# Four stacked graph layers on one core: rows turned by VectorE blocks and DMA moves, and one block around a batch norm

## The chip, the cores and the metric

The kernel runs as one program on one core of a Trainium2 chip. The core has TensorE (matrix products into eight PSUM banks of 128 x 512 fp32), VectorE, ScalarE, GpSimd and SyncE, which here only issues DMAs. The metric is the device time of one execution in microseconds; a kernel's time is the median over its runs. The profile comes from one further execution, whose own time is given beside its span.

## The reference, cut to what matters

16 graphs of 512 nodes with 128 features pass four graph layers, each behind a LayerNorm with ReLU and with its input added back. One matrix `adj` serves all.

```python
h = relu(layernorm(x)); x = x + gnn0(h, adj)   # A_hat h, W1, batch norm, ReLU, W2, batch norm
h = relu(layernorm(x)); x = x + gnn1(h, adj)   # two graph convolutions, then LSTMs over 1..4 nodes
h = relu(layernorm(x)); x = x + gnn2(h, adj)   # eight Euler steps of a graph diffusion
h = relu(layernorm(x)); x = x + gnn3(h, adj)   # three convolutions with adj*adj: 128 -> 256 -> 512 -> 128
```

All products are made to nearly fp32 accuracy: each operand is split into a high and a low part in a fast rounded type, and three products (high x high, low x high, high x low) are summed in a bank.

## The kernel before, in words

Everything stays in SBUF: `X`, 16 batches of four tiles of 128 nodes by 128 features, nodes on partitions. The kernel is a chain of stages; a barrier over all engines stands between two stages (line 86 in the profile). In a stage each engine has its own instruction list, and semaphores order them. Batches run in pairs (index s = 0, 1 within pair q) and, where four batches share a product, in groups of four (`quad`).

A split takes two engines: ScalarE writes the high part from the bank (functions ending in `_hi`), VectorE subtracts it from the bank and writes the low part (`_lo`). LayerNorm takes VectorE (`ln_stats`, `ln_rstd`), ScalarE (`ln_std`, `ln_apply`, which writes `XN`) and GpSimd (`ln_split`, which writes the high and low parts `HN`). `aggregate` is 12 matmuls: four tiles, three products each.

Around the second batch norm of the first layer there are two stages. In the first, TensorE makes one tile of P squared (a matrix for the third layer), then the product with W2 per batch (line 709); VectorE copies each result with its bias (`out2`, line 692) and takes the statistics of the copy (line 694). In the second, VectorE aggregates the statistics (line 779), ScalarE takes the root (line 727), and groups of four batches pass ScalarE (`normed`, line 734), four TensorE transposes per batch (line 773) and VectorE's addition to `X` (line 794), with three more tiles of P squared between them (line 761). The LayerNorm of the first pair of the second layer stands there too. The second layer's stage begins with the LayerNorm of its second pair and with `agg1` of both batches of the first; its first product with a weight is `wg0` (line 851).

The third layer replaces eight Euler steps by three aggregates: `y` (line 1468) turns the four tiles of `XN` on TensorE into one bank and multiplies `HN` with P transposed and P squared transposed into two more; ScalarE and VectorE split the three (`y_hi` line 1554, `y_lo` line 1681). `w` (lines 1487 to 1489) makes four tiles from them, nine matmuls each, into two banks in turn; VectorE adds a bias from the bank (`w_out`, line 1687), which frees it. Four batches then go through P cubed twice (`apply_cube`). TensorE's order in a group is

```python
w(2g,0)  y(2g+1,0)  w(2g,1)  y(2g+1,1)  w(2g+1,0)  w(2g+1,1)  y(2g+2,0)  cube  y(2g+2,1)  cube
```

The fourth layer makes per batch U1 (aggregate), H1, U2, H2 and S3 (`s3`, W3 times H2). S3 comes out with features on partitions: ScalarE copies it (`s3_copy`, line 1923), TensorE turns it (`turn`, line 1851), ScalarE and VectorE split it (`s3_hi` line 1927, `s3_lo` line 1994), and after each second pair the four batches' sum with the matrix is made, added to `X` (line 2022) and stored by SyncE (line 2043). `h1` waits for the low part of the S3 before it, which frees the bank that the turn used.

## Time and profile before

| | |
|---|---|
| time, median of 3 runs | 1177.75 us (1176.68 to 1178.69) |
| the profiled execution: time, span | 1179.69 us, 1177.9 us |
| TensorE busy | 1146.8 us, 97% of the span |
| TensorE weight loads | 943.2 us, 80% |
| VectorE busy | 655.2 us, 56% |
| ScalarE busy | 564.9 us, 48% |
| GpSimd busy | 411.7 us, 35% |
| granted TensorE clock, mean | 0.991 of full speed |

A row of a timeline gives start and length in us, the engine, the line, the operation with its tiles (written<-read) and, in brackets, the idle time of the engine before it with what ended it. Matmuls are pipelined: a row's length reaches into the next one, and the distance of two starts is what an instruction takes of TensorE's queue. A chain row gives start and length of one piece of the chain of work that ended last.

### The profile page before, as it was taken

The numbers are of one execution on the slowest core, as the hardware profiler recorded it, in microseconds if no ns is written. First come the engines' busy times: TensorE is split into PE (matmuls) and PEld (weight loads), VectorE is DVE, ScalarE is ACT, GpSimd is POOL, SyncE is SP. The second block draws the span as 40 slices with busy tenths as digits, with TensorE's granted clock in tenths as the row PEclk, the third lists the DMA queues.
The fourth block names the chain that finished last, engine by engine and source line by source line (L and its number), as shares of the span: only waits on it lengthen the run. The fifth ranks groups of instructions, "written<-read, shape, count | busy, mean of one in ns | idle before, by whom it ended". The sixth has DMA issues, their size and how long they took to land. (4 is left out here: it accounts for less than half of the span.)

```text
span 1177.9 us, 15872 instructions
## 1 busy us (share of the span) xinstructions
PE 1146.8 (97%) x5372; PEld 943.2 (80%) x5372; DVE 655.2 (56%) x1491; ACT 564.9 (48%) x1041; POOL 411.7 (35%) x439
## 2 busy tenths in 40 slices
PE   8999899999999999998999999999999999999998
PEld 7784478887877778785988989888788888888886
DVE  5867767764566777776654535545443443443332
ACT  5778545546877666665322212312344244243231
POOL 3763122287848997505620122214301001010000
PEclk8999989999999999999999999999999999999999
DMA  8000000000000000001000000000000100100001
GB/s 340 1 1 1 0 1 1 0 1 1 1 0 1 1 1 2 1 1 36 1 1 0 0 0 0 0 1 32 1 1 1 36 0 0 36 0 9 28 1 36
DMA packets 11957, 16.80 MB, mean 14 GB/s; under 512 B 769, under 2 KB 9730, under 8 KB 11010
## 3 DMA queue, kind: packets, MB, share of 16 engines
q1 hardware_dynamic: 11618, 15.99, 3.9%
q8 instruction: 29, 0.48, 0.2%
q10 hardware_dynamic: 288, 0.16, 0.1%
q14 instruction: 22, 0.18, 0.1%
HBM read 11.95 MB, written 4.19 MB: 14 GB/s over the span
## 5 line engine op out<-in xcount | busy, mean ns | idle before, releaser
L186 POOL CAST HN_hi<-XN 128x512 fp32r<-128x512 f32 x62 | 38.0, 613 | 523.3 <-ACT XN L178 384.8
L1273 ACT ACTIVATE bank<-bank,lstm_bias 128x512 f32<-128x512 f32 (+2 forms) x164 | 105.6, 646 | 39.3 <-PE bank L58 38.3
L178 ACT ACTIVATE XN<-X,shift,rstd 128x128 f32 (+1 forms) x256 | 104.9, 483 | 6.3 <-DVE shift L170 6.0
L188 POOL TENSOR_TENSOR HN_lo<-XN,HN_hi 128x512 fp32r<-128x512 f32 x62 | 80.7, 1301 | 5.0
L56 PE MATMUL bank<-lstm_x_hi,WihT_hi 128*128 128x512 f32 (+2 forms) x190 | 75.1, 395 | 2.3 <-DVE lstm_hs_lo L1327 1.7
L1157 POOL TENSOR_TENSOR lstm_x_lo<-H,lstm_x_hi 128x512 fp32r<-128x512 f32 (+2 forms) x55 | 75.2, 1367 | 4.5
L58 PE MATMUL bank<-lstm_x_hi,WihT_lo 128*128 128x512 f32 (+2 forms) x190 | 73.2, 385 | 0.0
L57 PE MATMUL bank<-lstm_x_lo,WihT_hi 128*128 128x512 f32 (+2 forms) x190 | 72.8, 383 | 0.0
L1989 DVE SCALAR_TENSOR_TENSOR H_lo<-bank,H_hi 128x512 fp32r<-128x512 f32 x64 | 44.3, 692 | 42.9 <-ACT H_hi L1919 42.9
L1687 DVE TENSOR_TENSOR H<-bank,bias_w 128x384 f32<-128x384 f32 x64 | 35.7, 558 | 53.6 <-PE bank L1489 53.6
L1558 ACT ACTIVATE Z_hi<-H 128x512 fp32r<-128x512 f32 x16 | 10.1, 632 | 109.2 <-DVE H L1687 109.2
L1919 ACT ACTIVATE H_hi<-bank 128x512 fp32r<-128x512 f32 x64 | 38.3, 598 | 40.3 <-PE bank L58 39.7
L1155 POOL CAST lstm_x_hi<-H 128x512 fp32r<-128x512 f32 (+2 forms) x55 | 43.6, 793 | 39.8 <-PE bank L58 33.1
L1278 ACT ACTIVATE lstm_tanh<-lstm_cell 128x512 f32<-128x512 f32 (+2 forms) x66 | 40.7, 617 | 33.5 <-DVE lstm_cell L1314 20.3
L1487 PE MATMUL bank<-Ms_hi,Y_hi 128*128 128x384 f32 x160 | 54.0, 337 | 0.0
L1489 PE MATMUL bank<-Ms_hi,Y_lo 128*128 128x384 f32 x160 | 53.9, 337 | 0.0
L148 DVE BATCH_NORM_STATS2 stats<-X 128x6 f32 (+1 forms) x256 | 52.4, 277 | 0.9 <-PEq L86 0.7
L56 PE MATMUL bank<-Z_hi,P3T_hi 128*128 128x512 f32 x128 | 50.2, 392 | 0.5 <-DVE Z_lo L1692 0.5
L57 PE MATMUL bank<-WqT_lo,GH_hi 128*128 128x512 f32 x128 | 50.3, 393 | 0.0
L1488 PE MATMUL bank<-Ms_lo,Y_hi 128*128 128x384 f32 (+1 forms) x160 | 50.2, 314 | 0.0
L58 PE MATMUL bank<-WqT_hi,GH_lo 128*128 128x512 f32 x128 | 50.1, 392 | 0.0
L58 PE MATMUL bank<-Z_hi,P3T_lo 128*128 128x512 f32 x128 | 50.0, 391 | 0.0
(320 smaller groups left out, 3356.9 us busy)
## 6 DMA issues: line engine op xcount, KB each, us to landing
out_dram<-X SPq DMA_DIRECT2D x16, 256.0 KB, 2.3
X<-x_dram SPq DMA_DIRECT2D x3, 1024.0 KB, 10.7
H<-adj_dram SPq DMA_DIRECT2D x4, 256.0 KB, 5.0
X<-x_dram SPq DMA_DIRECT2D x2, 512.0 KB, 7.3
AT_raw<-adjT_dram SPq DMA_DIRECT2D x1, 1024.0 KB, 14.4
adj<-adj_dram SPq DMA_DIRECT2D x1, 1024.0 KB, 17.2
Wih_raw<-L_WihT_dram SPq DMA_DIRECT2D x1, 1024.0 KB, 18.4
adj<-adjT_dram SPq DMA_DIRECT2D x1, 1024.0 KB, 4.8
```

The costliest lines, as they stand in the source:

```text
L56: nc.tensor.matmul(out, w[0], m[0], start=first, stop=False)
L57: nc.tensor.matmul(out, w[0], m[1], start=False, stop=False)
L58: return nc.tensor.matmul(out, w[1], m[0], start=False, stop=last)
L148: last = nc.vector.bn_stats(stats[:, s, t], X[:, bass.ds(2 * of + s, 1), t].rearrange("p a f -> p (a f)"))
L178: last = nc.scalar.activation(XN[s][:, t], X[:, bass.ds(2 * of + s, 1), t].rearrange("p a f -> p (a f)"), ACT.Relu, bias=shift[:, s, t:t + ...
L188: eng.tensor_tensor(HN[s][1][:], XN[s][:], as_f32(HN[s][0][:]), ALU.subtract).then_inc(ln.ready[s], 1)
L1157: nc.gpsimd.tensor_tensor(lo, x, as_f32(hi), ALU.subtract).then_inc(s_x[s], 1)
L1273: nc.scalar.activation(out[:, 0:w.cc(i)], bank[4 * s + g][:, 0:w.cc(i)], ACT.Tanh if g == G_ else ACT.Sigmoid, bias=lstm_bias[:, 4 * (w.p ...
L1487: nc.tensor.matmul(out, Y[s][k][0][:, cols], m_hi, start=(k == 0), stop=False)
L1488: nc.tensor.matmul(out[:, 0:rounded], Y[s][k][0][:, cols], m_lo[:, 0:rounded], start=False, stop=False)
L1489: last = nc.tensor.matmul(out, Y[s][k][1][:, cols], m_hi, start=False, stop=(k == KB - 1))
L1989: nc.vector.scalar_tensor_tensor(out=H2[s][1][:, o], in0=bank[4 * s + H2BANK[o]][:], scalar=0.0, in1=as_f32(H2[s][0][:, o]), op0=ALU.max, ...
```

## The change

It has three parts. New helpers serve the first two:

```diff
+
+        STREAM = 32
...
+        MOVES = 16 * BLOCKS * BLOCKS
+
+        def move_blocks(sp, turned, raw, moved):
+
+            for a in range(BLOCKS):
+                for b in range(BLOCKS):
+                    sp.dma_start(raw[b * STREAM:(b + 1) * STREAM, a * P:(a + 1) * P],
+                                 turned[a * STREAM:(a + 1) * STREAM, b].rearrange("p t j -> p (t j)")).then_inc(moved, 16)
...
+        def in_order(x):
+            return x.rearrange("p (t a j) -> p t a j", t=NT, a=BLOCKS)
...
+        def as_moved(x):
+            return x.rearrange("p (a t j) -> p t a j", t=NT, a=BLOCKS)
```

**Third layer.** For all batches but those of the first pair, VectorE turns the 32x32 blocks of `XN` into `turned`, and SyncE moves the blocks to their rows in `raw` by 16 DMAs; `y_hi` and `y_lo` read `raw` in place of the bank. Both buffers lie in a part of `H` that is free by then.

```diff
...
+                def move(q, s):
+                    sp.wait_ge(s_turned[s], q)
+                    if not isinstance(q, int) or q > 1:
+                        sp.wait_ge(s_ylo, KB * (2 * q + s - 2) + 1)
+                    move_blocks(sp, turned[s], raw[s], s_moved[s])
+
+                for s in range(2):
+                    move(1, s)
+                with sp.Fori(0, PAIRS - 2) as q:
+                    for s in range(2):
+                        move(q + 2, s)
...
                 def y(q, s):

                     pe.wait_ge(ln.ready[s], q + 2)
-                    for t in range(NT):
-                        last = nc.tensor.transpose(bank[3 * s][:, t * P:(t + 1) * P], XN[s][:, t], ident[:])
-                    last.then_inc(s_y, 1)
+                    if isinstance(q, int) and q == 0:
+                        for t in range(NT):
+                            last = nc.tensor.transpose(bank[3 * s][:, t * P:(t + 1) * P], XN[s][:, t], ident[:])
+                        last.then_inc(s_first, 1)
                     aggregate(bank[3 * s + 1][:], HN[s], PT).then_inc(s_y, 1)
...
+                    if isinstance(q, int) and q == 0:
+                        act.wait_ge(s_first, s + 1)
+                        nc.scalar.activation(Y[s][0][0][:], bank[3 * s][:], ACT.Copy).then_inc(s_yhi, 1)
+                    else:
+                        act.wait_ge(s_moved[s], MOVES * q)
+                        act.wait_ge(s_w, NT * (2 * q + s - 1))
+                        nc.scalar.activation(in_order(Y[s][0][0][:]), as_moved(raw[s]), ACT.Copy).then_inc(s_yhi, 1)
...
+                    else:
+                        nc.vector.tensor_tensor(in_order(Y[s][0][1][:]), as_moved(raw[s]), in_order(as_f32(Y[s][0][0][:])),
+                                                ALU.subtract).then_inc(s_ylo, 1)
...
+                def blocks(q, s):
+
+                    dve.wait_ge(ln.xn_ready[s], q + 1)
+                    if not isinstance(q, int) or q > 1:
+                        dve.wait_ge(s_moved[s], MOVES * (q - 1))
+                    nc.vector.transpose(turned[s], XN[s][:].rearrange("p t (b j) -> p b t j", b=BLOCKS)).then_inc(s_turned[s], 1)
...
                     w_out(q, 1, 0)
                     z_lo(g, 1)
                     y_lo(q + 1, 1)
+                    if more:
+                        blocks(q + 2, 0)
                     w_out(q + 1, 0, 1)
+                    if more:
+                        blocks(q + 2, 1)
                     w_out(q + 1, 1, 1)
...
                     if more:
                         y_lo(2 * g + 2, 1)
+                        blocks(q + 3, 0)
...
+                    if more:
+                        blocks(q + 3, 1)
...
                 y_lo(0, 1)
+                for s in range(2):
+                    blocks(1, s)
```

**Fourth layer.** For all pairs but the last, VectorE turns the blocks of S3 out of its bank, SyncE moves them, and the split is made in the next pair, between U2 and H2 for the first batch and behind H2 for the second. The sum over four batches stands behind the first pair of the next four. ScalarE's, VectorE's and TensorE's loops have their first two pairs and last two (ScalarE: all) written out.

```diff
...
-                def pair(q, more, opens):
-                    if opens is None:
-                        h1(q, 0)
-                        if more:
-                            u1(q + 1, 0)
-                        h1(q, 1)
-                    else:
-
-                        h1(q, 1)
-                        pe.wait_ge(s_fo, NT * opens + 1)
-                        u1(q + 1, 0)
-                    u2(q, 0, 2 * q + 3 if more else None)
-                    u2(q, 1)
-                    h2(q, 0)
-                    h2(q, 1)
-                    s3(q, 0)
-                    s3(q, 1)
-                    turn(q, 0)
-                    if more:
-                        u1(q + 1, 1)
-                    turn(q, 1)
-                def quad(g, more):
-                    pair(2 * g, True, g)
-                    pair(2 * g + 1, more, None)
-                    if more:
-                        h1(2 * g + 2, 0)
-                    pe.wait_ge(s_s3lo, 2 + 4 * g + 4)
+                def final(g):
+                    pe.wait_ge(s_s3lo, 4 * g + 4)
...
+                def pair(q, opens=None, closes=None, last=False):
+                    h1(q, 0)
+                    if opens is not None:
+                        pe.wait_ge(s_fo, NT * opens + NT + 1)
+                    if not last:
+                        u1(q + 1, 0)
+                    h1(q, 1)
+                    u2(q, 0, None if last else 2 * q + 3)
+                    u2(q, 1)
+                    h2(q, 0)
+                    h2(q, 1)
+                    s3(q, 0)
+                    s3(q, 1)
+                    if last:
+                        turn(q, 0)
+                        turn(q, 1)
+                    else:
+                        u1(q + 1, 1)
+                    if closes is not None:
+                        final(closes)
+
...
+                pair(0)
+                pair(1)
+                with pe.Fori(0, QUADS - 2) as g:
+                    pair(2 * g + 2, closes=g)
+                    pair(2 * g + 3, opens=g)
+                pair(LAST - 1, closes=QUADS - 2)
+                pair(LAST, opens=QUADS - 2, closes=QUADS - 1, last=True)
...
+                def s3_hi(q, s, h, finals):
+                    if finals is not None:
+                        act.wait_ge(s_f, NT * finals)
+                    act.wait_ge(s_moved[s], MOVES * (q + 1))
+                    nc.scalar.activation(in_order(S3[0][:, 2 * h + s].rearrange("p t f -> p (t f)")), as_moved(raw[s][:]),
+                                         ACT.Copy).then_inc(s_s3hi, 1)
...
                     u2_hi(q, 1)
+                    if not first:
+                        s3_hi(q - 1, 0, 1 - h, finals)
                     h2_hi(q, 0)
                     h2_hi(q, 1)
-                    s3_copy(q, 0)
-                    s3_copy(q, 1)
-                    s3_hi(q, 0, h)
+                    if not first:
+                        s3_hi(q - 1, 1, 1 - h, finals)
...
                 def s3_lo(q, s, h):
                     dve.wait_ge(s_s3hi, 2 * q + s + 1)
-                    nc.vector.tensor_tensor(S3[1][:, 2 * h + s].rearrange("p t f -> p (t f)"), bank[4 * s + 2][:],
-                                            as_f32(S3[0][:, 2 * h + s]).rearrange("p t f -> p (t f)"), ALU.subtract).then_inc(s_s3lo, 1)
+                    nc.vector.tensor_tensor(in_order(S3[1][:, 2 * h + s].rearrange("p t f -> p (t f)")), as_moved(raw[s][:]),
+                                            in_order(as_f32(S3[0][:, 2 * h + s]).rearrange("p t f -> p (t f)")), ALU.subtract).then_inc(s_s3lo, 1)
...
+                def blocks(q, s):
+
+                    dve.wait_ge(s_s3, 2 * q + s + 1)
+                    if not isinstance(q, int) or q > 0:
+                        dve.wait_ge(s_moved[s], MOVES * q)
+                    nc.vector.transpose(S3T[s][:].rearrange("p (a t i) -> p a t i", a=BLOCKS, t=NT),
+                                        bank[4 * s + 1][:].rearrange("p (t a j) -> p a t j", t=NT, a=BLOCKS)).then_inc(s_turned[s], 1)
...
                     u2_lo(q, 0)
                     u2_lo(q, 1)
+                    if not first:
+                        s3_lo(q - 1, 0, 1 - h)
                     h2_lo(q, 0)
                     h2_lo(q, 1)
-                    s3_lo(q, 0, h)
+                    if not first:
+                        s3_lo(q - 1, 1, 1 - h)
+                        blocks(q, 0)
+                        blocks(q, 1)
                         u1_lo(q + 1, 1)
+                    if closes is not None:
+                        final(closes)
...
+                def move(q):
+                    for s in range(2):
+                        sp.wait_ge(s_turned[s], q + 1)
+                        if not isinstance(q, int) or q > 0:
+                            sp.wait_ge(s_s3lo, 2 * q + s - 1)
+                        move_blocks(sp, S3T[s][:].rearrange("p (b t j) -> p b t j", b=BLOCKS, t=NT), raw[s][:], s_moved[s])
+
+                def store(g):
                     for t in range(NT):
                         sp.wait_ge(s_fo, 1 + NT * g + t + 1)
                         sp.dma_start(d["out"][:, t, bass.ds(4 * g, 4)], X[:, bass.ds(4 * g, 4), t]).then_inc(s_out, 16)
```

**Around the second batch norm.** The two stages become one. Statistics are taken from the bank and the bias is added to the mean; the last two batches are copied by ScalarE. The tiles of P squared and the turns follow the W2 products directly. The LayerNorm of the second pair (but its last application) and the first `agg1` move in from the next stage.

```diff
...
-                def out2(b):
-                    dve.wait_ge(s_w2, b + 1)
-                    nc.vector.tensor_scalar(H1[:, 0, b], bank[b % 4][:], col("b2"), None, ALU.add).then_inc(s_o, 1)
-                    dve.wait_ge(s_o, b + 1)
-                    nc.vector.bn_stats(st2[:, b], H1[:, 0, b])
-
-                for b in range(B):
-                    out2(b)
...
-        with stage() as c:
...
+                for b in range(B):
+                    bn1(b)
+                    if b == 2:
+                        power_out(0)
+                for b in range(B - LATE, B):
+                    act.wait_ge(s_st2, b - (B - LATE) + 1)
+                    nc.scalar.activation(H1[:, 0, b], bank[b % 4][:], ACT.Identity, bias=col("b2")).then_inc(s_olate, 1)
...
+                act.wait_ge(s_mv[1], 1)
+                nc.scalar.activation(bn_std[:, C1:C1 + 1], bn[:, C1, 1:2], ACT.Sqrt, bias=eps_col[:]).then_inc(s_std[1], 1)
+                act.wait_ge(s_sc[1], 4)
+                act.wait_ge(s_olate, LATE)
                 normed(0)
                 normed(1)
                 power_out(1)
@@ -746,45 +715,100 @@
                 power_out(2)
                 normed(2)
                 ln_apply(act, ln, 1, 0)
+                ln_std(act, ln, 1)
                 power_out(3)
                 normed(3)
+                ln_apply(act, ln, 0, 1)
...
-                pe.sem_inc(s_t, 4)
-                for i in range(QUADS):
-                    if i < NT - 1:
-                        power_tile(1 + i)
+                def turned(i):
...
+                pe.wait_ge(s_jhi, 1)
+                power_tile(1)
+                turned(0)
+                power_tile(2)
+                turned(1)
+                pe.wait_ge(s_pow2, 1)
+                power_tile(3)
+                turned(2)
+                pe.wait_ge(s_jlo, NT)
+                pe.wait_ge(ln.ready[0], 2)
+                aggregate(bank[4][:], HN[0], AT).then_inc(s_a1, 1)
+                turned(3)
...
+                def out2(b):
+                    dve.wait_ge(s_w2, b + 1)
+                    last = nc.vector.bn_stats(st2[:, b], bank[b % 4][:])
+                    if b < B - LATE:
+                        nc.vector.tensor_scalar(H1[:, 0, b], bank[b % 4][:], col("b2"), None, ALU.add).then_inc(s_o, 1)
+                    return last
+
+                for b in range(B):
+                    last = out2(b)
+                    if b >= B - LATE:
+                        last.then_inc(s_st2, 1)
+                dve.wait_ge(s_st2, LATE)
                 dve.sem_inc(s_x, 4)
-                nc.vector.bn_aggr(bn[:, C1], st2[:].rearrange("p b k -> p (b k)")).then_inc(s_mv, 1)
+                nc.vector.bn_aggr(bn[:, C1], st2[:].rearrange("p b k -> p (b k)")).then_inc(s_mv[1], 1)
+                dve.wait_ge(s_mv[1], 1)
+                nc.vector.tensor_tensor(bn[:, C1, 0:1], bn[:, C1, 0:1], col("b2"), ALU.add).then_inc(s_mean, 1)
+                dve.wait_ge(s_mean, 1)
+                scale_and_shift(1, slice(C1, C1 + 1), col("g2"), col("be2"))
...
-                for i in range(1, QUADS):
-                    add(i)
+                add(1)
+                ln_stats(dve, ln, 1)
+                add(2)
+                ln_rstd(dve, ln, 1)
+                add(3)
```

In the second layer's stage that leaves:

```diff
-                agg1(0, 0)
+                pe.sem_inc(s_a1, 1)
                 agg1(0, 1)
...
-                ln_taken(act, ln)
-                ln_std(act, ln, 1)
-                ln_apply(act, ln, 0, 1)
-                agg1_hi(0, 0)
+                agg1_hi(0, 0, 4)
                 ln_apply(act, ln, 1, 1)
...
-                ln_taken(dve, ln)
-                ln_stats(dve, ln, 1)
-                ln_rstd(dve, ln, 1)
-                agg1_lo(0, 0)
+                ln_taken(dve, ln, 2)
+                agg1_lo(0, 0, 4)
```

## Rows read from the trace of the kernel before

**Rows 1.** Stretches: length, busy us (count) of PE, PEld, DVE, ACT, POOL, clock, DMA share, GB/s
```profile
124.95:128.50 3.55, 1.58 (x3) 0.63 (x3) 2.48 (x6) 0.29 (x1) 0.00 (x0) 0.83 0.01 2
...
562.40:632.00 69.60, 69.60 (x352) 61.64 (x351) 35.61 (x82) 20.55 (x44) 23.90 (x23) 1.00 0.00 1
838.50:1177.00 338.50, 332.85 (x1576) 276.72 (x1576) 133.66 (x282) 121.30 (x228) 26.64 (x28) 1.00 0.04 13
```

**Rows 2.** Chain in order of time, a turn in the fourth layer
```profile
908.26 0.44 PE bank L1851 x4
```

**Rows 3.** Timeline of TensorE, a turn in the third layer
```profile
708.45 0.60 PE L1468 MATMUL bank<-ident,XN 128*128 128x128 f32 x4
708.80 0.48 PE L56 MATMUL bank<-PT_hi,HN_hi 128*128 128x512 f32 x1
709.12 0.40 PE L57 MATMUL bank<-PT_lo,HN_hi 128*128 128x512 f32 x1
709.35 0.39 PE L58 MATMUL bank<-PT_hi,HN_lo 128*128 128x512 f32 x1
```

**Rows 4.** Timeline of TensorE, before a sum over four batches in the fourth layer
```profile
912.92 0.28 PE L57 MATMUL bank<-W1s_lo,U_hi 128*128 128x256 f32 x1
913.03 0.28 PE L58 MATMUL bank<-W1s_hi,U_lo 128*128 128x256 f32 x1
913.56 0.50 PE L56 MATMUL bank<-S_hi,WqT_hi 128*128 128x512 f32 x1 [0.24 <-DVE S_lo L1994]
```

**Rows 5.** Waits of TensorE: us in total, times, longest us
```profile
PE bank L56 <- DVE S_lo L1994: 2.4, 5, 1.4
```

**Rows 6.** Groups of VectorE by line: busy us, mean ns | idle before, releaser
```profile
L1681 DVE TENSOR_TENSOR Y_lo<-bank,Y_hi 128x512 fp32r<-128x512 f32 x40 | 27.3, 687 | 28.9 <-ACT Y_hi L1554 28.9
```

**Rows 7.** Timeline of the third layer, middle of a group
```profile
728.13 0.56 DVE L1687 TENSOR_TENSOR H<-bank,bias_w 128x384 f32<-128x384 f32 x1 [0.20 <-PE bank L1489]
...
729.46 0.34 PE L1487 MATMUL bank<-Ms_hi,lstm_x_first_hi 128*128 128x384 f32 x1
...
743.31 0.58 ACT L1554 ACTIVATE lstm_x_first_hi<-bank 128x512 fp32r<-128x512 f32 x1
```

**Rows 8.** Timeline of the third layer, first group
```profile
562.98 1.64 ACT L178 ACTIVATE XN<-X,shift,rstd 128x128 f32<-128x128 f32 x4
...
564.01 0.56 DVE L1687 TENSOR_TENSOR H<-bank,bias_w 128x384 f32<-128x384 f32 x1
...
565.34 0.34 PE L1487 MATMUL bank<-Ms_hi,lstm_x_first_hi 128*128 128x384 f32 x1
...
571.73 0.59 ACT L1554 ACTIVATE lstm_x_first_hi<-bank 128x512 fp32r<-128x512 f32 x1
```

**Rows 9.** Timeline of SyncE's queue: issues of loads
```profile
5.08 0.85 SPq L340 DMA_DIRECT2D wgn<-L_Wg_dram  x1
...
797.47 0.43 SPq L1447 DMA_DIRECT2D W3s_raw<-L_W_dram  x1
```

**Rows 10.** DMA issues by line: count, KB each, median us to landing
```profile
out_dram<-X SPq DMA_DIRECT2D x16, 256.0 KB, 2.3
```

**Rows 11.** Timeline around the second batch norm and the next stage's start
```profile
125.93 0.69 DVE L694 BATCH_NORM_STATS2 st<-H 128x6 f32<-128x512 f32 x1
...
127.03 0.59 DVE L779 BATCH_NORM_AGGREGATE bn<-st 128x2 f32<-128x96 f32 x1 [0.40 <-PEq L86]
...
128.76 2.93 ACT L734 ACTIVATE Y<-H,bn_shift,bn_scale 128x512 f32<-128x512 f32 x4 [0.81 <-DVE bn_shift L787]
...
138.67 1.65 ACT L178 ACTIVATE XN<-X,shift,rstd 128x128 f32<-128x128 f32 x4 [0.59 <-DVE shift L170]
...
149.81 0.69 DVE L794 TENSOR_TENSOR X<-bank,X 128x512 f32<-128x512 f32 x1 [0.16 <-PE bank L773]
...
151.25 0.80 PE L56 MATMUL bank<-AT_hi,HN_hi 128*128 128x512 f32 x1 [1.48 <-POOLq L214]
...
158.43 0.28 PE L851 MATMUL bank<-Wg_hi_lo,AG_hi 128*128 128x256 f32 x1
```

More of the change, by code:

```diff
@@ L699, in _ @@
-            @block.tensor
-            def _(pe):
-                for k in range(NT):
-                    last = nc.tensor.matmul(bank[7][:], Pn[:, k, 0:P], PT_first[:, k], start=(k == 0), stop=(k == NT - 1))
-                last.then_inc(s_pow, 1)
-                for b in range(B):
-                    if b >= 4:
-                        pe.wait_ge(s_o, b - 3)
-                    for h in range(C1):
-                        pe.wait_ge(s_y, C1 * b + h + 1)
-                        last = nc.tensor.matmul(bank[b % 4][:], W2T[:, h], Y1[b % 4][:, h], start=(h == 0), stop=(h == C1 - 1))
-                    last.then_inc(s_w2, 1)
@@ L774, in _ @@
                         last.then_inc(s_t, 1)
+                power_tile(0)
+                for b in range(B):
+                    if b >= 4:
+                        pe.wait_ge(s_o, b - 3)
+                    for h in range(C1):
+                        pe.wait_ge(s_y, C1 * b + h + 1)
+                        last = nc.tensor.matmul(bank[b % 4][:], W2T[:, h], Y1[b % 4][:, h], start=(h == 0), stop=(h == C1 - 1))
+                    last.then_inc(s_w2, 1)
+                pe.sem_inc(s_t, 4)
@@ new lines, in _ @@
+                for h in range(C1):
+                    last = nc.vector.bn_aggr(bn[:, h], st1[:, h].rearrange("p b k -> p (b k)"))
+                last.then_inc(s_mv[0], 1)
+                g, be = rows["g1"][0], rows["be1"][0]
+                scale_and_shift(0, slice(0, C1), vec[:, g:g + C1], vec[:, be:be + C1])
+                def out2(b):
[4 more added lines that the diff above has]
+                    return last
@@ L1777, in graph_stack_kernel @@
             S3T = [sb(c, f"S3T_{s}", [P, N]) for s in range(2)]
+            raw = [sb(c, f"S3_moved_{s}", [P, N]) for s in range(2)]
+            s_turned = [sem(c, f"l3_blocks_turned_{s}") for s in range(2)]
+            s_moved = [sem(c, f"l3_blocks_moved_{s}") for s in range(2)]
+            LAST = PAIRS - 1
             ln = LN(c, "l3")
@@ L1848, in turn @@
                 def turn(q, s):
-                    pe.wait_ge(s_s3c, 2 * q + s + 1)
+                    pe.wait_ge(s_s3c, s + 1)
                     for t in range(NT):
@@ L2006, in pair @@
+                def pair(q, h, closes=None, more2=True, first=False, last=False):
+                    h1_lo(q, 0)
+                    if not last:
+                        u1_lo(q + 1, 0)
+                    h1_lo(q, 1)
                     if more2:
@@ L2029, in _ @@
[L2029 to L2036 removed]
+                pair(0, 0, first=True)
+                pair(1, 1)
+                with dve.Fori(0, QUADS - 2) as g:
+                    pair(2 * g + 2, 0, closes=g)
+                    pair(2 * g + 3, 1)
@@ L2038, in _ @@
+                pair(LAST - 1, 0, closes=QUADS - 2, more2=False)
+                pair(LAST, 1, closes=QUADS - 1, more2=False, last=True)
             @block.sync
             def _(sp):
-                with sp.Fori(0, QUADS) as g:
+                def move(q):
+                    for s in range(2):
+                        sp.wait_ge(s_turned[s], q + 1)
+                        if not isinstance(q, int) or q > 0:
+                            sp.wait_ge(s_s3lo, 2 * q + s - 1)
+                        move_blocks(sp, S3T[s][:].rearrange("p (b t j) -> p b t j", b=BLOCKS, t=NT), raw[s][:], s_moved[s])
@@ L2043, in _ @@
                         sp.dma_start(d["out"][:, t, bass.ds(4 * g, 4)], X[:, bass.ds(4 * g, 4), t]).then_inc(s_out, 16)
+                move(0)
+                move(1)
+                with sp.Fori(0, QUADS - 2) as g:
+                    move(2 * g + 2)
+                    store(g)
+                    move(2 * g + 3)
+                move(LAST - 1)
+                store(QUADS - 2)
+                store(QUADS - 1)
                 sp.wait_ge(s_out, 16 * NT * QUADS)
```

240 lines of the change are left out of this document (109 added, 131 removed).

## The prediction

> **What bounds the kernel now.** I read the page's busy shares first, then the stretches, then the chain in order of time. On the page TensorE is far ahead of the other engines; the stretches say where. In one group of four batches of the third layer TensorE is busy for all 69.60 us, in the fourth layer for 332.85 of 338.50 us, while VectorE has 35.61 and 133.66 us of work and ScalarE less [rows 1]. So in those layers whatever leaves TensorE's queue shortens the run, and work added to VectorE or the DMA queue costs only where it makes TensorE wait. The stretch around the second batch norm is the opposite: from 124.95 to 128.50 TensorE has 1.58 us of work in 3.55, and the granted clock there averages 0.83, a mix of 2.4 and 1.2 GHz [rows 1].
>
> **Turns taken from TensorE.** Each layer turns 16 batches with four transposes each. The chain books a batch's four at 0.44 us [rows 2]. The third layer agrees: from a turn's start (708.45) to the second matmul behind it (709.12) pass 0.67 us, and one such matmul follows another after 0.23 (709.12, 709.35) [rows 3]; the turn's part is again 0.44, which I take. The batches of the first pair keep their turns in the third layer, those of the last pair in the fourth, so 2 x 14 go: 28 x 0.44 = 12.3 us, 6.2 in each layer. Bounds: 0.35, the start-to-start alone (708.45 to 708.80), gives 9.8; 0.60, the length of the four in that view, 16.8 [rows 3].
>
> Here the Trainium skill speaks against the change. "VectorE: DVE Perf Modes", The three transpose paths, gives TensorE 390 ns and VectorE 311 ns for a 128x128 bf16 turn, says that VectorE turns 32x32 blocks only, and advises TensorE. By its figure 28 x 4 x 0.39 = 43.7 us would leave TensorE; the rows have the duration itself, 0.11 us of queue per turn, and I go by them.
>
> **The wait for the last low part.** Before, the sum over four batches follows its last turn directly. Between the last matmul ahead of it (913.03) and its first (913.56) pass 0.53 us where such matmuls start 0.11 apart (912.92, 913.03): 0.41 lost, and the row names VectorE's S_lo [rows 4]. The view of waits counts five such waits [rows 5]: before the first three sums, before the last pair's first product, and the longest, 1.4 us, in the last pair itself. After, the sum is done a whole pair later, and the high and low parts sit between U2 and H2 work. What is late next there: the bank that the blocks read, released after one 0.7 us VectorE instruction while TensorE has the other batch's product and U1 ahead. I count 4 x 0.41 = 1.6 us gone. The end of the kernel is unchanged: the last pair still turns on TensorE.
>
> **VectorE blocks.** One per batch, 512 columns. The trace has no such instruction; a 128x512 subtraction takes 0.687 us and a 128x384 addition 0.56 [rows 6, 7]. Bounds 0.56 and 1.38 (two passes of 0.69); I take 0.7. Three places matter. (a) Third layer, mid-group: VectorE starts the first W copy at 728.13, 0.20 us after Y_lo ended [rows 7]; the block goes between, so that copy ends at 729.2 instead of 728.7. TensorE needs it for the third tile, which begins at 729.46 [rows 7]: covered by 0.2 us; at 1.38 it costs 0.4, three times. (b) The other blocks stand ahead of copies that have 0.6 us or more. (c) First group: the block of the second batch waits for XN, done at 564.62 (562.98 + 1.64), and stands before the W copy at 564.01 [rows 8]. New order: first block to 564.7, second to 565.45, copy 0.56 to 566.0. TensorE wanted that bank at 565.34: 0.7 us lost, once; 2 us at the upper bound. The fourth layer's blocks replace a ScalarE copy and stand before U1_lo, with the next pair's products as cover.
>
> **DMA moves.** 16 per batch, 16 KB each, all from SyncE, which is idle there. An issue holds SyncE 0.43 us; one took 0.85 [rows 9]. A store with the same 512-byte rows lands 2.3 us after issue [rows 10]. So a batch takes 16 x 0.43 + 2.3 = 9.2 us from its block. Mid-group the block ends at 728.7, the moves at 737.9, and ScalarE reads them at 743.31 [rows 7]: covered by 5.4 us. At 0.85 they end at 744.6, 1.3 us late, with 11 us of TensorE work behind. In the first group the block ends at 564.7, the moves at 573.9, and ScalarE used to read at 571.73 [rows 8]: 2.2 us late. VectorE's Y_lo and the W copy behind it then end near 577.3; TensorE, whose next W product begins near 574.6 with two free banks of about 1.5 us each, needs the copy at 577.6, so I cost it at nothing; at 0.85 each (580.6) it costs 5 to 6 us, once. In the fourth layer a moved batch is read more than 20 us later, behind two U2 products. SyncE's output stores stand behind a pair's moves and are waited for only at the end.
>
> On such transfers the Trainium skill's "DMA: Bandwidth & Descriptors", Bandwidth, warns that those under 64 KB are dominated by descriptors, and Anatomy of one DMA gives each a fixed 2.0 us or so. By its figure, paid one after another, the moves would take 448 x 2.0 = 896 us, which does not fit into the two layers. That an issue holds the queue for 0.43 while a transfer lands after 2.3 [rows 9, 10] speaks for overlap.
>
> Third layer: 6.2 - 0.7 = 5.5. Fourth: 6.2 + 1.6 = 7.8.
>
> **One block around the second batch norm.** Before, VectorE copies the last batch, takes its statistics (125.93 + 0.69), stands idle for the barrier (0.40) and aggregates to 127.62; ScalarE's normed batches start at 128.76 [rows 11]. After, the statistics read the bank, one copy (some 0.75) earlier, and that barrier is gone; the mean's added bias runs beside ScalarE's root, and ScalarE's own copy of the last batch gives back 0.1 to 0.2. I put the normed batches 1.0 earlier, at 127.76. TensorE does its second power tile in the gap, where now it is short of work [rows 1]. From there ScalarE's queue sets the end: four groups of normed batches at 2.93 = 11.7, three copies at 0.59, two roots at 0.3 each, three LayerNorm applications at 1.65 [rows 8, 11], and 1.3 us of waits for VectorE's statistics: 127.76 + 20.3 = 148.05. The barrier then costs what it costs now, 0.75 (150.5 to 151.25), so the next stage starts at 148.8. It has one aggregate fewer: 12 matmuls at 0.23 = 2.8 us from 148.8 to 151.6, where the first Wg product now starts at 158.43. That is 6.8 us earlier, all on TensorE's path.
>
> Of that I give one part back. After idle near 2 us the trace shows matmuls at 1.2 GHz, the one at 151.25, 0.80 us long after 1.48 idle, among them [rows 11]. The new order still leaves TensorE mostly idle from 145 to 148.8, waiting for normed batches and the barrier. If the low clock meets the aggregate there as it does now, eight or so matmuls take 0.43 instead of 0.23, 1.7 us. I take 6.8 - 1.7 = 5.1; bounds 3.4 (twice that) and 6.8.
>
> **Sum.** 5.5 + 7.8 + 5.1 = 18.4 us. The profiled execution took 1179.7 (its span 1177.9 and 1.8 around it), 1.9 above the median of the runs, so 1161.3 by it and 1159.4 by the median; part of that difference may be the clock in this very stretch. I say 1160.
>
> **Rivals.**
> - Moves late at the start: issues cost near 0.85. For it: that row [rows 9]. Against: the other at 0.43. 1160 + 5 = 1165. Chance 0.08.
> - The batch-norm block gives nothing: ScalarE takes over a LayerNorm and a root, and the next stage waits for it. Against: the sum above ends 2.4 us before the old stage. 1160 + 5 = 1165. Chance 0.08.
> - The turns were hidden: TensorE reaches the next wait earlier and stands there. For it: VectorE in the third layer is about half busy and sits behind each product. Against: no idle in 69.60 us [rows 1]. Then 12.3 are not returned: 1172. Chance 0.09, a third of it with the other gains eaten as well, which ends within 0.2%.
> - The queue becomes the bound, the side of slower: moves that wait for one another cost a landing each, 2.3 us. The third layer needs 224 between its first block (564.7) and the end of its aggregates, behind which SyncE loads the next weights (797.47), some 230 us; the fourth 224 in some 270 of its 338.50. So it decides from 1.03 us per move; from 1.11 it eats all 18.4, and at 2.3 adds 285 + 245: 1690. Against it only the issue rows of other shapes. Chance 0.06.
>
> **Chances.** Forecast 0.69, from 1156 (low clock absent, nothing lost in the first group) to 1164 (longer blocks, low clock twice). With the two cases at 1165 the range 1155 to 1168 holds about 0.84. A measurement here tells 0.2%, 2.4 us, from nothing: faster 0.91, same 0.03, slower 0.06.
>
> **What would show it.** After: transposes of XN and S3T x8 each; no wait for S_lo but in the last pair; SyncE's issues about 0.43 each; VectorE's transposes near 0.7 us; the Wg product near 152 to 154. Wrong if TensorE shows repeated waits behind Y_lo, W copies or S_hi, if a move's issue exceeds 1 us, or if the Wg product starts after 155.

## The result, and the profile after

The changed kernel took 1165.1 us (median of 4 runs, 1163.59 to 1166.46), the kernel before beside it 1177.22; the ratio is 0.9896, with a 95% interval of 0.9880 to 0.9913. So it is faster, by 12.1 us and not by 17 to 18. The time lies in the range given (1155 to 1168) and 1.1 us outside the forecast's own (1156 to 1164). The range reached that far because it took in two rivals at 1165.

From the page of the changed kernel: busy time and share, and at the end the moves (count, size, median us from issue to landing).

```profile
span 1161.8 us, 15901 instructions
...
PE 1131.0 (97%) x5260; PEld 930.7 (80%) x5260; DVE 670.9 (58%) x1518; ACT 558.2 (48%) x1029; POOL 410.8 (35%) x439
...
H<-H SPq DMA_DIRECT2D x224, 16.0 KB, 1.8
S_moved<-S3T SPq DMA_DIRECT2D x224, 16.0 KB, 1.8
```

The two profiled executions differ by 16.1 us. Cut at starts that both kernels have, TensorE's first Wg product, its first turn of the third layer and its first H1, this is where they went (us):

| stretch | predicted | before | after | difference |
|---|---|---|---|---|
| start to the first Wg product | -5.1 | 158.43 | 152.64 | -5.8 |
| from there to the third layer's first turn | 0 | 391.86 | 390.16 | -1.7 |
| third layer | -5.5 | 288.20 | 286.57 | -1.6 |
| fourth layer, to the end | -7.8 | 339.41 | 332.43 | -7.0 |

The second row is not the change: in the changed kernel's second profile (below) it is 391.84 again; only in the first was the clock 1.00 from 526 to 540, in the second and in before it was 0.88. Nor is all of the first row the change: two kernels below that have the old code up to there (the third and the fourth layer changed alone) reach the first Wg product at 155.82 and 156.53, not at 158.43. From 127 to 132 the clock is 0.66 in before and 1.00 in both of them. The profiled execution of before was 2.5 us over the median of its runs, that of after 1.5 under, which is how 16.1 by the profiles are 12.1 by the medians. The third layer is where the prediction failed.

The third and the fourth layer before, as in [rows 1] (length, then busy us and count of PE, PEld, DVE, ACT, POOL, clock, DMA share, GB/s):

```profile
550.29:838.49 288.20, 286.36 (x1432) 252.32 (x1433) 144.52 (x344) 79.56 (x166) 81.28 (x75) 1.00 0.01 4
838.49:1177.90 339.41, 332.86 (x1576) 276.73 (x1576) 133.66 (x282) 121.30 (x228) 26.64 (x28) 1.00 0.04 13
```

In the changed kernel, a stretch of the third layer's first group and then the two layers:

```profile
557.00:626.60 69.60, 66.68 (x318) 58.58 (x318) 36.02 (x84) 18.53 (x39) 21.49 (x21) 0.98 0.09 19
...
542.80:829.37 286.57, 281.96 (x1376) 248.05 (x1377) 152.24 (x358) 79.70 (x166) 80.78 (x75) 0.99 0.07 16
829.37:1161.80 332.43, 325.90 (x1520) 271.13 (x1520) 144.32 (x296) 113.37 (x214) 26.60 (x28) 1.00 0.09 24
```

In a first-group stretch as long as the 69.60 us where TensorE had no idle before, it now stands for 2.9 us, at a clock of 0.98. TensorE's waits (in total, times, longest) name the places; the four short waits for `S_lo` [rows 5] are gone, the one in the last pair stays:

```profile
PE bank L1533 <- DVE H L1751: 2.9, 2, 2.6
...
PE bank L56 <- POOL HN_lo L188: 2.5, 2, 1.4
...
PE bank L56 <- POOLq L214: 2.1, 1, 2.1
...
PE bank L56 <- DVE S_lo L2080: 1.4, 1, 1.4
```

The first row is the wait for a W copy (`w_out`, now line 1751); the second holds one of 1.1 us at the start of the fourth layer (below). On TensorE's timeline, the two waits for a W copy stand at 558.35, as predicted for the copy behind the second block, and at 572.72, the third tile of the second batch's `w` (the seventh in all; the expectations below call it the fifth w product):

```profile
557.65 0.33 PE L1535 MATMUL bank<-Ms_hi,Y_lo 128*128 128x384 f32 x1
558.35 0.44 PE L1533 MATMUL bank<-Ms_hi,lstm_x_first_hi 128*128 128x384 f32 x1 [0.36 <-DVE H L1751]
...
569.83 0.34 PE L1535 MATMUL bank<-Ms_hi,Y_lo 128*128 128x384 f32 x1
572.72 0.63 PE L1533 MATMUL bank<-Ms_hi,Y_hi 128*128 128x384 f32 x1 [2.55 <-DVE H L1751]
573.15 0.52 PE L1534 MATMUL bank<-Ms_lo,Y_hi 128*128 128x384 f32 x1
573.47 0.52 PE L1535 MATMUL bank<-Ms_hi,Y_lo 128*128 128x384 f32 x1
```

Behind the second wait the products start 0.32 us apart, where 0.18 is usual (569.54 after 569.36): the granted clock is 0.50, 1.2 GHz, until 576.24, which costs half of 3.1 us more. What made the copy late is read backwards from it. (`lstm_x_first` is the buffer that holds the first part of Y; `H<-H` are the moves, as `turned` and `raw` lie in `H`.) VectorE, timeline:

```profile
556.43 1.42 DVE L1745 STREAM_TRANSPOSE H<-XN 128x512 f32<-128x512 f32 x2
...
570.31 0.69 DVE L1734 TENSOR_TENSOR lstm_x_first_lo<-H,lstm_x_first_hi 128x512 fp32r<-128x512 f32 x1 [3.89 <-ACT lstm_x_first_hi L1602]
570.92 1.28 DVE L1738 TENSOR_TENSOR Y_lo<-bank,Y_hi 128x512 fp32r<-128x512 f32 x2
572.12 1.01 DVE L1751 TENSOR_TENSOR H<-bank,bias_w 128x384 f32<-128x384 f32 x2
```

ScalarE in turn waited for the moved batch, and SyncE needed 21.27 us for the 32 moves of two batches:

```profile
569.65 0.63 ACT L1602 ACTIVATE lstm_x_first_hi<-H 128x512 fp32r<-128x512 f32 x1 [4.75 <-DMA H<-H]
```

```profile
557.16 21.27 SPq L250 DMA_DIRECT2D H<-H  x32
```

That is 0.66 us per move, not the 0.43 of [rows 9], and 16 of them take 10.6 us. The batch is read 12.5 us after its block (557.13 to 569.65) in place of 9.2.

### The profile page after: what moved, and what is told of

Read it like the earlier page. It is cut to its first block and busy times, and to the rows that moved or that the text cites. A ratio compares the mean times of both kernels' runs of the same rounds, so it can differ in the third digit from the quotient of the medians.

```text
span 1161.8 us, 15901 instructions
## 1 busy us (share of the span) xinstructions
PE 1131.0 (97%) x5260; PEld 930.7 (80%) x5260; DVE 670.9 (58%) x1518; ACT 558.2 (48%) x1029; POOL 410.8 (35%) x439
## 5 line engine op out<-in xcount | busy, mean ns | idle before, releaser
L178 ACT ACTIVATE XN<-X,shift,rstd 128x128 f32<-128x128 f32 (+1 forms) x256 | 104.9, 483 | 5.5 <-DVE shift L170 5.1
L56 PE MATMUL bank<-WqT_hi,GH_hi 128*128 128x512 f32 x128 | 50.1, 391 | 0.0
```

The lines of the kernel that those rows point to most:

```text
L56: nc.tensor.matmul(out, w[0], m[0], start=first, stop=False)
L178: last = nc.scalar.activation(XN[s][:, t], X[:, bass.ds(2 * of + s, 1), t].rearrange("p a f -> p (a f)"), ACT.Relu, bias=shift[:, s, t:t + ...
```

## The experiments

**Each part alone.** The kernel before with one part of the change (the diff above, cut into its three parts).

```diff
+            LATE = 2
...
+                for s in range(2):
+                    blocks(1, s)
...
+                def pair(q, opens=None, closes=None, last=False):
```

> The kernel before with the one block around the second batch norm and nothing else of the change. Theory: the block gives the 5 to 6 us that the profiles show from the barrier to the first Wg product, and nothing downstream takes it back: about 1171.5 us, 5 to 6 under before. Rival 1 (the block's gain is given back by a low clock after the barrier in most runs): 1 to 3 us. Rival 2 (the rest of the missing gain is here, the profiled runs being lucky): under 1 us.

> The kernel before with only the third layer's turns moved to VectorE and DMAs. Theory: 14 turns at 0.44 us leave TensorE (6.2 us), but the moves of the first pair, issued every 0.65 us and not every 0.43, are read 2 to 3 us too late, TensorE stands for that time, its clock falls to 1.2 GHz behind it, and some 5 us are lost in the first group: 1 to 2 us under before. Rival (the layer gives its 5.5 us and the gain went missing elsewhere): 5 to 6 us under before.

> The kernel before with only the fourth layer's part. Theory: 14 turns at 0.44 us and four waits of 0.41 us go (7.8 us), and one new wait of 1.3 us at the layer's first U1 stands against them: 6.5 to 7 us under before. Rival (the moves and VectorE's blocks delay TensorE further in the runs that were not profiled): 3 to 5 us under before.

Measured, each against the kernel before on the same chip (1177.45, 18 runs): the block 1172.41, ratio 0.9959 (0.9943 to 0.9974); the third layer 1174.54, 0.9978 (0.9962 to 0.9994); the fourth 1168.41, 0.9925 (0.9907 to 0.9943). The medians give 5.0, 2.9 and 9.0 us. The intervals are 2 us to either side, so the profiles decide. By its median the block gives what was expected; the third layer lies between its theory and its rival, and the fourth 2 us over its theory; both intervals reach down to the theories. The three add up to 16.9 us, where the changed kernel gives 12.1 and 13.5 (its second timing, below); with intervals this wide it is not shown that anything is lost between the parts. In the block's profile, the next stage begins after 2.11 us of idle, yet its products follow 0.23 us apart, and the first Wg product stands at 150.97, against 152.64 in the full change, where seven took 0.43 each:

```profile
148.07 0.50 PE L56 MATMUL bank<-AT_hi,HN_hi 128*128 128x512 f32 x1 [2.11 <-POOLq L214]
...
150.74 0.39 PE L58 MATMUL bank<-AT_hi,HN_lo 128*128 128x512 f32 x1
150.97 0.28 PE L878 MATMUL bank<-Wg_hi_lo,AG_hi 128*128 128x256 f32 x1
```

So the low clock behind this barrier, priced at 1.7, comes in some executions (1.4 us: 148.35 to 152.64 takes 4.29, here 2.90) and not in others. Against the third layer's kernel, which has the old stages and a clock of 1.00 behind the barrier as well, the block gives 155.82 - 150.97 = 4.9 us. Neither rival of the block holds. The third layer, changed alone, takes 285.03 us, 3.2 less than before; TensorE's wait for the W copy is there again, 2.4 us, but at full clock. The fourth takes 332.37, as in the full change:

```profile
546.38:831.41 285.03, 280.44 (x1376) 246.52 (x1377) 152.30 (x358) 79.59 (x166) 80.88 (x75) 1.00 0.07 17
```

```profile
836.43:1168.80 332.37, 325.82 (x1520) 271.04 (x1520) 144.31 (x296) 113.47 (x214) 26.61 (x28) 1.00 0.09 24
```

**The second pair turned on TensorE.** In the third layer the moves begin with the third pair, so the first moved batch has a group's time.

```diff
                 def y(q, s):
...
-                    if isinstance(q, int) and q == 0:
+                    if isinstance(q, int) and q < 2:
...
-                for s in range(2):
-                    move(1, s)
-                with sp.Fori(0, PAIRS - 2) as q:
+                for s in range(2):
+                    move(2, s)
+                with sp.Fori(0, PAIRS - 3) as q:
```

> The changed kernel, but in the third layer the second pair keeps its turns on TensorE too, so the moves begin with the third pair, whose blocks are read a group later. Theory (the first group's late moves cost some 5 us, the stall and the low clock behind it): two turns come back (0.9 us) and 5 us go, so some 4 us under the changed kernel, 1160 to 1161 us, and no wait of TensorE near the fifth w product. Rival (the lateness only passes on to the next group, since the moves take longer than the blocks' lead everywhere): within 1 us of the changed kernel or above it, with the same wait one group later.

1161.91 us, ratio 0.9861 (0.9839 to 0.9882), 0.9 over what was expected. No wait for a W copy is left, and the layer is 4.0 us shorter than in the first profile of the full change (2.2 than in its second, below), though two more batches are turned in it:

```profile
544.23:826.76 282.53, 280.83 (x1384) 247.33 (x1384) 151.35 (x356) 79.56 (x166) 81.17 (x75) 1.00 0.06 15
```

The lateness is the first group's alone; the rival falls. And 12 batches' turns fewer than before save 288.20 - 282.53 = 5.67 us, 0.47 each.

**Issues or bytes.** For the second pair of the third layer, half of the moves (the others are left out, and the semaphore is raised for them), or all of them with half of each row.

```diff
-                    move(1, s)
+                    sp.wait_ge(s_turned[s], 1)
+                    for a in range(2):
...
+                    sp.sem_inc(s_moved[s], MOVES // 2)
```

```diff
-                    move(1, s)
+                    sp.wait_ge(s_turned[s], 1)
...
+                            sp.dma_start(raw[s][b * STREAM:(b + 1) * STREAM, a * P:a * P + P // 2],
+                                         turned[s][a * STREAM:(a + 1) * STREAM, b, 0:2].rearrange("p t j -> p (t j)")).then_inc(s_moved[s], 16)
```

> The changed kernel in which 8 of the 16 moves of each batch of the second pair in the third layer are left out (so half of those batches' rows are not moved). Theory (the batch is late because SyncE issues one move every 0.65 us): 8 x 0.65 + 1.2 = 6.4 us per batch, the first ready near 563.5, and TensorE's wait of 2.7 us at the fifth w product is gone; the wait of 0.5 us for the W copy behind the two blocks stays. Rival (the batch is late because the first block comes late or ScalarE reads late): the wait of 2.5 us or more stays.

> The changed kernel in which each of the 16 moves of the second pair in the third layer takes half the row, 256 bytes in place of 512 (so half of those batches' columns are not moved). Theory (the number of issues sets the time, not the bytes): 16 issues still take 10.5 us, and TensorE's wait of 2.5 to 2.7 us at the fifth w product stays. Rival (the bytes or the packets set it): the batch is ready in some 6 us and the wait is gone.

One execution each, 1162.25 and 1166.16 us, so their profiles are what counts. Both came out as the theory had it. Half the moves (two batches, SyncE's timeline, TensorE's waits, the layer): only the wait of 0.4 us behind the block is left, and the layer takes 282.15 us.

```profile
558.61 10.96 SPq L1486 DMA_DIRECT2D H<-H  x16
```

```profile
PE bank L1538 <- DVE H L1756: 0.4, 1, 0.4
```

```profile
544.28:826.43 282.15, 280.07 (x1377) 246.47 (x1377) 152.53 (x358) 79.62 (x166) 80.85 (x75) 1.00 0.07 16
```

Half the bytes: 20.81 us for 32 issues in place of 21.27, the second wait still 2.0 us, at 1.2 GHz behind it, and 286.11 us for the layer.

```profile
558.61 20.81 SPq L1486 DMA_DIRECT2D H<-H  x32
```

```profile
PE bank L1537 <- DVE H L1755: 2.4, 2, 2.0
```

```profile
544.24:830.35 286.11, 282.02 (x1376) 248.05 (x1377) 152.38 (x358) 79.73 (x166) 80.95 (x75) 0.99 0.07 16
```

**Two issuing engines.** ScalarE issues half of the first moved batch.

```diff
                 ln_apply(act, ln, 1, 1)
+                act.wait_ge(s_turned[0], 1)
+                move_blocks(act, turned[0], raw[0], s_moved[0], range(2, 4))
...
-                    move(1, s)
+                move(1, 0, range(2))
+                move(1, 1)
```

> The changed kernel, but of the first moved batch of the third layer (the first of its second pair) ScalarE issues 8 of the 16 moves, beside SyncE's 8, in a stretch where ScalarE is idle for 5.15 us. Theory (the rate of one issuing engine sets the time): the batch is ready 6.5 to 7.5 us after its block and not 12.5, TensorE's wait of 2.3 to 2.6 us at the fifth w product is gone, the third layer takes 282 to 282.6 us as with half the moves, so 1160 to 1161 us. Rival (both engines' moves pass the same DMA engines, which set the rate, or ScalarE's issues delay its own next copies): the wait stays, or a new one stands behind Z_hi, and the time is 1163 us or more.

1160.45 us, ratio 0.9856 (0.9828 to 0.9883). TensorE's wait at the fifth w product is gone with all 14 turns away, only the 0.4 us behind the block stays, and the layer takes 282.19. The batch is read 8.0 us after its block (558.31 to 566.31), a little later than the 6.5 to 7.5 expected. ScalarE spends 6.19 us on 8 issues, and its next copy starts at 565.01; counted from the layer's start (543.95, against 542.80) that is 1.6 us later than in the changed kernel, without a wait of TensorE for it:

```profile
558.32 6.19 ACTq L250 DMA_DIRECT2D H<-H  x8
565.01 0.64 ACT L1609 ACTIVATE Z_hi<-H 128x512 fp32r<-128x512 f32 x1 [6.73 <-issue]
...
566.31 0.63 ACT L1602 ACTIVATE lstm_x_first_hi<-H 128x512 fp32r<-128x512 f32 x1 [0.23 <-DMA H<-H]
```

```profile
543.95:826.14 282.19, 280.14 (x1377) 246.45 (x1377) 152.57 (x358) 79.75 (x166) 80.83 (x75) 1.00 0.07 17
```

SyncE's own 24 issues of the two batches take 15.82 us beside it, 0.66 each as before. So 32 moves are issued in 15.82 us in place of 21.27: what lies behind the issuing engine did not set the rate.

Here the Trainium skill, "Perfetto Trace Analysis", DMA Optimizations, has the repair: where generating the descriptors, and not the transfer, is the bottleneck, it says that balancing the DMAs over the engines that can issue them may help. This run agrees: the wait of 2.3 to 2.6 us went.

**The changed kernel again, and its new wait in the fourth layer.** In the first pair both H1 products are put ahead of U1, on the three engines, beside the repair of the second pair.

```diff
                     h1(q, 0)
+                    if first:
+                        h1(q, 1)
...
                         u1(q + 1, 0)
-                    h1(q, 1)
+                    if not first:
+                        h1(q, 1)
```

> The changed kernel once more, for a narrower time. If the three parts add up as measured alone (5.0, 2.9 and 9.0 us), 1160 to 1161 us; if the first timing stands, 1164 to 1166. Theory, for the stall at the fifth w product: in every profiled run of the changed third layer TensorE stands there 2.5 to 2.7 us, and in some runs 1.2 GHz follows for some 3 us, in others not, so single runs of it lie up to 2 us apart for this reason alone.

> The changed kernel with two repairs: the second pair of the third layer turned on TensorE, and in the fourth layer's first pair both H1 products ahead of the next U1. Theory: the second takes away the wait of 1.3 us for GpSimd's low part, which was hidden behind H1 before: some 1.2 us under the kernel with the first repair alone, 1160.5 to 1161 us, with no idle of TensorE over 0.3 us between the layer's first H1 and its sixth product. Rival (the second H1 waits for VectorE or ScalarE instead, since its U1 parts come from the stage before): the same time as with one repair, with a wait for U1_lo or H_lo in the place.

> The kernel with two repairs (second pair of the third layer turned on TensorE, both H1 products ahead of the next U1) once more, beside the two others: 1158 to 1159 us; 282.5 us for the third layer in every profile.

The changed kernel took 1163.69 us this time (6 runs, 1161.58 to 1166.11), ratio 0.9890 (0.9871 to 0.9909): between the two expectations. Its third layer had the wait (2.3 us) at full clock and took 284.76, 1.8 less than in the first profile. So these 1.8 us come and go from run to run.

```profile
543.12:827.88 284.76, 280.41 (x1376) 246.50 (x1376) 152.36 (x358) 79.64 (x166) 80.92 (x75) 1.00 0.07 17
```

With both repairs: 1158.29, ratio 0.9835 (0.9816 to 0.9854), and again 1158.02, 0.9838 (0.9815 to 0.9862); these intervals lie below those of the changed kernel. In the changed kernel's fourth layer, GpSimd ends the low part 2.7 us after the layer's first product (at 832.10), and U1 stands behind one H1 only:

```profile
829.37 0.39 PE L56 MATMUL bank<-W1s_hi,U_hi 128*128 128x256 f32 x1 [1.20 <-DVEq L2129]
...
830.77 0.28 PE L58 MATMUL bank<-W1s_hi,U_lo 128*128 128x256 f32 x1
832.15 0.50 PE L56 MATMUL bank<-WqT_hi,HN_hi 128*128 128x512 f32 x1 [1.10 <-POOL HN_lo L188]
```

With the H1 products together U1 follows without a wait, and the layer is 1.36 us shorter (332.43 to 331.07), as expected:

```profile
829.35 0.28 PE L58 MATMUL bank<-W1s_hi,U_lo 128*128 128x256 f32 x1
829.47 0.49 PE L56 MATMUL bank<-WqT_hi,HN_hi 128*128 128x512 f32 x1
```

```profile
544.09:826.63 282.54, 280.84 (x1384) 247.33 (x1384) 151.49 (x356) 79.60 (x166) 81.24 (x75) 1.00 0.06 15
826.63:1157.70 331.07, 325.62 (x1520) 271.00 (x1520) 144.35 (x296) 113.49 (x214) 26.66 (x28) 1.00 0.09 24
```

The medians differ from the kernel with one repair by 3.6, more than this, but the intervals of the two ratios overlap; and in that one's profile 1.2 GHz followed the last pair's wait as well (its fourth layer took 334.14). The 1.36 of the profiles is what is shown.

**Three repairs.** Two issuing engines, the second block behind the first W copy, and the H1 order.

```diff
-                for s in range(2):
-                    blocks(1, s)
+                blocks(1, 0)
...
+                        if opens and t == 1:
+                            blocks(1, 1)
```

> The changed kernel with three repairs: the first moved batch issued by SyncE and ScalarE, the block of the second batch placed behind the first W copy, and both H1 products ahead of the next U1 in the fourth layer's first pair. Theory: the third layer takes 281.6 to 282.2 us with no wait of TensorE behind a W copy, the fourth 331.1 us to its end as with its repair alone; 0.4 to 0.9 us under the kernel that turns the second pair on TensorE, 1157.5 us. Rival (the peeled group of VectorE, or the later second block, makes the next copies late): a wait behind a W copy or Y_lo in the first group, and the time at or over that kernel's.

A miss: 1160.73 us, ratio 0.9855 (0.9828 to 0.9883), 2.7 over the kernel with two repairs. By its own steps it did what was expected: no wait behind a W copy, 281.66 us for the third layer. But its fourth took 332.74, since 1.2 GHz followed the last pair's wait (the third stretch):

```profile
544.50:826.16 281.66, 279.94 (x1377) 246.48 (x1377) 151.63 (x358) 79.64 (x166) 80.91 (x75) 1.00 0.07 17
826.16:1158.90 332.74, 327.26 (x1520) 272.16 (x1520) 144.48 (x296) 113.49 (x214) 26.67 (x28) 0.99 0.09 24
1142.30:1145.80 3.50, 3.49 (x8) 2.73 (x9) 0.00 (x0) 0.00 (x0) 0.00 (x0) 0.52 0.00 0
```

The other 2.0 us lie ahead of its edits: its third layer starts at 544.50, that of the kernel with two repairs at 542.52 in the second profile. The rival, a late copy in the first group, did not happen. Whether something in this kernel favours the low clock, or its four runs met it by chance, stays open. The lowest medians are those of the kernel with two repairs, though its intervals overlap those of the two kernels with two issuing engines. Two issuing engines with the H1 order alone were not run.

## Why the prediction was right or wrong

What bounds the layers was read rightly: turns taken from TensorE's queue came back as time. One term, the moves, was put at nothing and was not, and one wait was not seen. That the time met the rival at 1165 is in part luck: late moves cost less than its 5 us, and the rest comes from the other wait and from the base.

- **Turns.** 0.44 us each was right: 0.47 by the third layer without late moves. The fourth layer with its order mended is 339.41 - 331.07 = 8.3 us shorter; less the 1.6 of waits, 0.48 for each of 14. So TensorE's queue does give back the turns; the rival that they are hidden falls.
- **Wait for the low part.** Right: five before, one after.
- **VectorE blocks.** Right: 0.70 us from SBUF and 0.72 from the bank, for 0.7.

```profile
L2093 DVE STREAM_TRANSPOSE S3T<-bank 128x512 f32<-128x512 f32 x14 | 10.0, 717 | 20.7 <-PE bank L58 20.7
L1745 DVE STREAM_TRANSPOSE H<-XN 128x512 f32<-128x512 f32 x14 | 9.8, 702 | 0.0
```

  The first W copy behind two of them cost 0.5 us (558.35 after 557.65, where 0.18 is usual), for 0.7.
- **Moves, the step that failed.** "16 x 0.43 + 2.3 = 9.2 us" was 12.5. The price of an issue came from loads of the weights [rows 9]; the move's is 0.66; a landing took 1.8, not 2.3. The fixed 2.0 us that the prediction takes from the Trainium skill ("DMA: Bandwidth & Descriptors", Anatomy of one DMA) stands there for DMAs that GpSimd issues; these moves overlapped, as the prediction held. The chain behind it was the right one: `Y_hi`, `Y_lo`, W copy, fifth product, with "577.3" against "577.6" as its margin. That left 0.3 us of cover, and 3.3 more had to show. So "I cost it at nothing" was a term of 2.6 us (284.76 against 282.15 with half the moves), and of 4.4 where the clock fell behind it (286.57). The rival "moves late at the start" named the place, at 1165; at 0.08 it had too little of the chance for a cover of 0.3 us and two issue rows that differ by a factor of two. Its price was also set too low for its own 0.85: 580.6 is where the moves end, and the copy, 3.4 us behind them as behind 573.9, would end at 584.0, 6.4 us late. Mid-group and in the fourth layer the covers held, as predicted.
- **A wait not seen.** The new order in the fourth layer's first pair moved U1 ahead of an H1 that had hidden GpSimd's low part: 1.3 us, so that the fourth layer gave 7.0 and not 7.8. The prediction costed the added and removed instructions there and not the order's cover at the stage's start.
- **Batch norm.** Right in its steps: ScalarE's normed batches start at 127.72, for 127.76 (before: 128.76 [rows 11]); the first Wg product at 152.64, for 152 to 154. Of the 5.8 us in the table the block is worth 4.9 at equal clock, and 3.9 where 1.2 GHz stands behind the barrier in both (156.53 in the fourth layer's kernel, 152.64), for 5.1; the 158.43 it was counted from was late. The low clock there was also read wrongly: in before it does not follow the 1.48 us of idle at 151.25 but is there already from 148 to 149 (clock 0.50).

```profile
127.72 2.93 ACT L691 ACTIVATE Y<-H,bn_shift,bn_scale 128x512 f32<-128x512 f32 x4 [0.89 <-DVE bn_shift L786]
```

- **The base.** The sum was taken from a profiled execution that was 2.5 us over the median of its kernel here. The two kernels with the same code up to the first Wg product reach it 1.9 and 2.6 us earlier, so much of this seems to lie there; part of it was seen ("the clock in this very stretch"). By the median the same sum ends at 1159; with the third layer's 2.6 to 4.4 and the 1.3 us it is 1163 to 1165, close to the two timings (1165.1, 1163.69).

## What to carry to other kernels

When work goes from an engine to a chain of many small DMAs, price the issue by its own kind and size, multiply by the count, and compare the end with the first use of the pipeline, where the lead is shortest; starting the chain one group later put two batches' turns back and still gained 2.2 to 4.0 us. When an order is rewritten, check at each stage's start what the old order had covered. And where runs of one kernel differ by 4 us, read stage lengths from profiles: those of the third and the fourth layer repeated within 0.3 us wherever the code and the clock were the same. And check that the profile you subtract from is not itself a late one: here it was, by 2.5 us.

## What the runs showed of the hardware that was not expected

- A move of 32 rows between two places of SBUF holds its issuing engine some 0.6 us (median 591 ns on SyncE in the changed kernel), and this hardly changes between 512 and 256 bytes per row: 21.27 and 20.81 us for 32. The Trainium skill, "DMA: Bandwidth & Descriptors", Bandwidth, says that transfers under 64 KB are dominated by descriptors. Its rows are loads that GpSimd issues; that halving the bytes took only 2% off here agrees.
- On two engines at once, SyncE kept its 0.66 us per issue (24 in 15.82), while 8 took ScalarE 6.19 us, 0.77 each (7.00 in the kernel with three repairs). ScalarE issuing alone was not run, so whether the company slows it stays open.
- The same wait of TensorE was followed by 1.2 GHz (clock 0.50) in some executions and not in others: behind idle of 2.55 and 2.0 us in the third layer (the changed kernel, half the bytes), not behind 2.29 and 2.4 (the changed kernel again, the third layer alone). What decides was not tried.
